# Two runs of 24 products per head pair instead of four of 12, and six further edits, in a Mamba-2 style layer on one core

## The chip, the cores and the metric

The program runs on one core of a Trainium2 chip. The metric is the device time of one execution in microseconds (us). Engines: PE (TensorE, products; PEld is its weight load), DVE (VectorE), ACT (ScalarE), POOL (GpSimd) and SP (SyncE, which issues the transfers).

## The reference, cut to what matters

x has 1024 tokens of 512 numbers. It is normalized, and two branches work on it:

```
xn = layernorm(x)
proj = xn @ in_proj_w.T                  # gate 8192 | x 8192, B 1024, C 1024 | dt 128
xBC = silu(causal_conv4(xBC) + conv_b)   # 4 taps along the tokens
# 128 heads of 64 channels, 8 groups; B and C (128 numbers) are shared by the 16 heads of a group
dt = softplus(dt + dt_bias);  dA = -exp(A_log) * dt
y_intra = (C B^T * decay * dt) x         # inside a chunk of tokens
states  = sum of dt * decay_to_end * B x # one state (64 x 128) per chunk and head
prev    = running: decay * prev + states # over the chunks, in order
y = y_intra + (C * exp(cum)) prev + D * x
g = y * silu(gate);  g = g * rsqrt(mean(g^2) over a group + eps) * norm_w
s = g @ out_w.T                          # 8192 -> 512
ffn = xn @ W_base.T + b + LoRA experts (top 2 of 8, rank 16)
out = x + s * silu(ffn)
```

The reference cuts the tokens into chunks of 32; the recurrence is the same for any chunk length, and the kernel takes 128.

## The kernel before

All in float32. A large product is made as three float32r products of high and low parts (hi·hi, hi·lo, lo·hi, `split_terms`), each 128x128 by 512 columns. So a projection of a 128-channel tile over 512 tokens (half h of the 1024) is 4 slices x 3 = 12 products: `project(g, n, h)`, line L880 of the profile. Small products (scores, states, intra, inter) and transposes are plain float32 with 128 columns; one shows in the profile as one or two records.

The prologue normalizes x, turns it to channels by tokens (xnT_hi, xnT_lo), computes dt and its cumulative sums, the ffn branch (its factor goes to HBM, ffn_factor), and the first projections. The mixer then loops over the 8 groups. A group has a tile for B, one for C, and 8 head pairs p, each with an x tile and a gate tile. Every engine has its own written order, and semaphores (`need`, `did`) tie them; there is no planner. While a pair is worked on, PE projects the tiles of the next one, so the small products stand between projections. For a pair p inside a group PE's order is

```
intra(p-1, 0), intra(p-1, 1), inter(p-1, 0)
turn_x(p, 0), project(4+2p, 0)            # x tile of the next pair
inter(p-1, 1), turn_x(p, 1), project(4+2p, 1)
states(p, 0), project(5+2p, 0)            # gate tile of the next pair
states(p, 1), project(5+2p, 1)
```

In it turn_x (L951) transposes half of the pair's x tile; DVE's `xdt_` (L1290) multiplies it by dt, and POOL's `xdl_` by the decay; states (L965) makes the chunk states from that; DVE's `carry` (L1303 copy, L1309 steps) runs them over the chunks into `prev`, seven steps for half 0 and six for half 1, each on the one before; intra (L976) and inter (L987) make the two parts of y; DVE's `combine` (L1324, L1329, L1332) adds them; DVE's `decayed_scores` (L1318) makes the weights of half 0 of the next intra from ACT's decays, POOL makes those of half 1. The x tile of the next pair goes through ACT's `take` (L1064), DVE's `convolve` (three operations, L1251), ACT's tanh (L1069) and DVE's `silu` (L1269); the gate tile through ACT's tanh and DVE's `silu_gate` (L1274).

The transposes of both halves, xdt_ and the states of both halves use one PSUM bank, bank 3, one after another. Two lines tie this, in turn_x:

```
if h: need(pe, xdt_done, g, 2 * p + 1)
else: need(pe, state_step, g, 13 * p)     # for p > 0; pair 0 waits for the scores
```

so turn_x(p, 0) waits for all 13 steps of carry(p-1, 0) and carry(p-1, 1), and turn_x(p, 1) for xdt_(p, 0). States(p, 0) waits for xdt_(p, 1), states(p, 1) for carry(p, 0).

After the eighth pair the output products of the group (L902, 24 for each of 8 token chunks) are made while the next group begins. Their weights' low parts are made by `low_out` (L1343) and the low parts of g by `low_first` and `low_g`. For the last group, `output_front` makes the first 12 of the 24 products of two chunks early, in pair 7. At the end the sum is multiplied by the ffn factor on DVE (L1455), x is added on POOL (the last chunk on DVE, L1460), and each chunk is stored; the factor and x are loaded chunk by chunk.

Of the kernel before, what the change touches and what calls it, by code (L numbers as in the profile page):

```python
# [12 lines left out]
P = 128  # L13
# [31 lines left out]
def prologue(nc, d, xnh, xnl, c, w, stored, cpar_early):  # L45

    with ExitStack() as ctx:  # L47
# [12 lines left out]
        rstd = sb("rstd", [P, NC])  # L60
        wdt, wdth, wdtl = sb("wdt", [P, KT * P]), sb("wdth", [P, KT * P], F32R), sb("wdtl", [P, KT * P], F32R)
# [37 lines left out]
        s_stat, s_ve, s_rstd, s_xn = sem("stat"), sem("ve_s"), sem("rstd_s"), sem("xn")  # L99
# [21 lines left out]
                 + [("base", m, FF_BANKS[m]) for m in range(4)]  # L121
                 + [("hT", f, f) for f in range(2)]
                 + [("T", 0, 4), ("T", 1, 5)]
# [52 lines left out]
        def _(pool):  # L176
# [12 lines left out]
            for b in range(2):  # L189
                hb = slice(b * NC // 2, (b + 1) * NC // 2)  # L190
                pool.wait_ge(s_ve, b + 1)
                pool.tensor_tensor(rstd[:, hb], ve[:, hb], mhalf[:, hb], ALU.pow).then_inc(s_rstd, 1)
            for n, (lo, raw, hi) in enumerate(((wral, wra, wrah), (wbl, wb, wbh))):
                pool.wait_ge(s_hi, n + 2)
                pool.tensor_tensor(lo[:, :], raw[:, :], hi[:, :], ALU.subtract).then_inc(s_lo, 1)
# [21 lines left out]
        def _(pe):  # L217
# [11 lines left out]
            def x_(m):  # L229
                if m == 0:  # L230
                    pe.wait_ge(s_const, 2)
                pe.wait_ge(s_xn, m + 1)
                return turn(bank("x", m), [xin[:, m, k * P:(k + 1) * P] for k in range(KT)])

            def dt_(h):

                if h == 0:
                    pe.wait_ge(s_lo, 1)
                    pe.wait_ge(s_xl, NC)
# [65 lines left out]
        def _(act):  # L305
# [4 lines left out]
            hi(0, wdth, wdt, s_wd)  # L310
            for m in range(NC):
                made(act, "x", m)
# [5 lines left out]
            def tanh(m):  # L318
# [3 lines left out]
                act.activation(th[:, m % 2, :], ff[:, m, :], ACT.Tanh, scale=0.5).then_inc(s_th, 1)  # L322
# [26 lines left out]
            act.mul(c["cpar"][:, :, :], c["cpar"][:, :, :], 0.5).then_inc(s_half, 1)  # L349
            act.wait_ge(s_dv, 4)  # L350
# [22 lines left out]
            tanh_conv(1)  # L373
            ahead(3)
            for f in range(2):
                made(act, "hT", f)
                act.copy(hwT[:, f * HALF:(f + 1) * HALF], bank("hT", f)).then_inc(s_hw, 1)
            for m in range(NC):
# [3 lines left out]
        def _(dve):  # L382
# [17 lines left out]
            for m in range(NC):  # L400
                dve.wait_ge(s_rstd, 1 + 2 * m // NC)
                dve.tensor_scalar(xin[:, m, :], xin[:, m, :], mv[:, m, 0:1], rstd[:, m:m + 1],
                                  ALU.subtract, ALU.mult).then_inc(s_xn, 1)
            for m in range(NC):
# [91 lines left out]
            def take_ffn(m):  # L496
                made(dve, "ffn", m)
                dve.tensor_tensor(ff[:, m, :], bank("ffn", m), bb[:, :], ALU.add).then_inc(s_ff, 1)
# [7 lines left out]
            dve.wait_ge(s_bt, 32)  # L506
# [17 lines left out]
def mixer(nc, d, xnh, xnl, c, w, stored, cpar_early):  # L524

    with ExitStack() as ctx:
# [15 lines left out]
        cpar_b, cpar = c["cpar_b"], c["cpar"]  # L542
        dn = sb("dn", [P, 2, NP])
# [52 lines left out]
        fin_in = [sem("fin_in0"), sem("fin_in1")]  # L596
        fin_mul, fin_add = sem("fin_mul"), sem("fin_add")
# [32 lines left out]
        FRONT = 4  # L630
# [23 lines left out]
        def front_high(m):  # L654
            return wh[:, 0, :] if m else gh[:, 0:FRONT * P]
# [17 lines left out]
        def _(sp):  # L673
# [11 lines left out]
            def group(g, first, last=False):  # L685
# [9 lines left out]
                if first:  # L695
                    sp.wait_ge(const[0], 1)
# [6 lines left out]
                             .broadcast_to([P, NC, GH])).then_inc(sc_in[0], 16)  # L703
                for h in range(2):
                    load_cum(g, 0, h)
                sp.dma_start(dn[:, :, :], d["dn"][g]).then_inc(dn_in[0], 16)
# [24 lines left out]
            group(G - 1, False, True)  # L731
            for m in range(NC):

                if m == 0:
                    need(sp, y_done, G, 0)
                    need(sp, x_turned, G, 0)
                if m >= 2:
                    sp.wait_ge(fin_add[0], m - 1)
                sp.dma_start(xc[:, 0, sl(m % 2)], d["g2"][m]).then_inc(fin_in[m % 2][0], 16)
                sp.dma_start(xc[:, 1, sl(m % 2)], d["x"][m]).then_inc(fin_in[m % 2][0], 16)  # L740
                if m >= 1:
                    sp.wait_ge(fin_add[0], m)
                    sp.dma_start(d["out"][m - 1], th[:, sl((m - 1) % 2)]).then_inc(fin_st[(m - 1) % 2][0], 16)
            sp.wait_ge(fin_add[0], NC)
            sp.dma_start(d["out"][NC - 1], th[:, sl((NC - 1) % 2)]).then_inc(fin_st[(NC - 1) % 2][0], 16)
# [5 lines left out]
        def _(pool):  # L751
# [55 lines left out]
            def group(g, first, last=False):  # L807
# [10 lines left out]
                for p in range(NP):  # L818
# [9 lines left out]
                    decayed_scores(g, p, 1)  # L828
                    if p + 1 == NP:
# [9 lines left out]
                    if 2 <= p < 2 + OW_OWN:  # L839
                        low_out(g, p - 2)  # L840
                    if last and p + 2 == NP:
                        low_front(g, 0)
                        low_front(g, 1)

# [5 lines left out]
            add_sq(G, NP - 1, 1, 1)  # L850
            norm(G, 1)
            for m in range(NC - 1):
                pool.wait_ge(fin_mul[0], m + 1)
                if m >= 2:
                    pool.wait_ge(fin_st[m % 2][0], 16 * (m // 2))
                pool.tensor_tensor(th[:, sl(m % 2)], acc[:, sl(m % 2)], xc[:, 1, sl(m % 2)], ALU.add)\
                    .then_inc(fin_add[0], 1)
# [690 lines left out]
```

## Time and profile before

| | |
|---|---|
| time, median of 3 runs | 1676.08 us (1676.04 to 1677.58) |
| time of the profiled execution | 1676.49 us |
| its span, first to last instruction | 1674.8 us |
| mean granted clock of TensorE | 0.999 |
| busy: PE, PEld | 98%, 82% |
| busy: DVE, ACT, POOL | 81%, 70%, 59% |

Busy shares are means over stages with different limits. The granted clock is a share of 2.4 GHz. PE's records are pipelined: a product's duration overlaps the next, so a step's cost is read from start to start. A row's "x12" is the number of instructions merged in it; what stands in brackets is idle time of the engine just before, and what ended it.

### The profile page before, as it was taken

Reading aid. Unit: us, or ns where it says so; the run is one execution under the profiler, and the core shown is the slowest. Engines: PE = TensorE matmul, PEld = TensorE weight load, DVE = VectorE, ACT = ScalarE, POOL = GpSimd, SP = SyncE. Lnnn points to the kernel's source line nnn. Section 1 sums busy time; section 2 is a strip of 40 time slices with the busy share of each in tenths; the row PEclk is TensorE's granted clock in tenths of the full one; section 3 lists DMA queues with packets and bytes.
Section 4 is the critical chain, followed back from the end, with each engine's and each line's share of the span. In section 5 each row is a group of like instructions: output and inputs, shape, how many; then the busy total and the mean of one; then the engine's idle time right before and its main releaser. Section 6 shows DMA issues by size and latency. Waiting matters only on the chain.

```text
span 1674.8 us, 28895 instructions
## 1 busy us (share of the span) xinstructions
PE 1639.5 (98%) x9960; PEld 1378.3 (82%) x9960; DVE 1359.0 (81%) x2232; ACT 1170.1 (70%) x2449; POOL 982.9 (59%) x733
## 2 busy tenths in 40 slices
PE   6999999999999999999999999999999999999988
PEld 5778888888888888888888888888888888888876
DVE  6769995899849998499976998589984999849994
ACT  4278973799638994499826896379963899449980
POOL 4047871588516883178813786158851688318872
PEclk9999999999999999999999999999999999999999
DMA  3152221322122221223113222132212222122204
GB/s 127 60 205 89 83 63 33 124 98 90 52 78 88 87 83 39 101 83 101 51 39 120 89 96 68 36 107 95 89 52 82 89 82 84 39 101 95 83 29 148
DMA packets 78625, 140.58 MB, mean 84 GB/s; under 512 B 18320, under 2 KB 20368, under 8 KB 77328
## 3 DMA queue, kind: packets, MB, share of 16 engines
q1 hardware_dynamic: 78480, 138.73, 25.0%
q8 instruction: 81, 1.33, 0.3%
q14 instruction: 64, 0.52, 0.1%
HBM read 132.41 MB, written 6.30 MB: 83 GB/s over the span
## 4 chain that ended last, share of the span: by engine, by line
PE 87%; DVE 4%; issue 2%; POOL 1%; DMA 1%; ACT 1%; SPq 0%; DVEq 0%; POOLq 0%; ACTq 0%
PE ps L880 45%; PE ps L902 18%; PE ps L976 7%; PE ps L987 6%; PE ps L965 6%; PE ps L951 3%; DVE ow_r L1343 1%; PE ps L889 1%; PE ps L933 1%; DVE gT_r L1348 1%; DMA cb<-cum_rows 0%; PE ps L939 0%; DVE ps L1329 0%; DVE prev L1309 0%; DVE acc L1251 0%
## 5 line engine op out<-in xcount | busy, mean ns | idle before, releaser
L880 PE MATMUL ps<-xnT_hi,wh 128*128 128x512 f32 x1128 | 463.1, 411 | 0.3 <-PEq L47 0.3
L880 PE MATMUL ps<-xnT_hi,wl 128*128 128x512 f32 x1128 | 443.0, 393 | 0.0
L880 PE MATMUL ps<-xnT_lo,wh 128*128 128x512 f32 x1128 | 441.3, 391 | 0.0
L1084 ACT ACTIVATE lm<-cb,sTg 128x128 f32<-128x128 f32 x1024 | 325.5, 391 | 118.5 <-PE ps L902 115.3
L762 POOL TENSOR_TENSOR xdl<-xdt,sTg 128x512 f32<-128x512 f32 x128 | 161.2, 1259 | 283.0 <-issue 206.1
L1251 DVE SCALAR_TENSOR_TENSOR acc<-ps,cpar,acc 128x1023 f32<-128x1023 f32 (+2 forms) x213 | 272.7, 1280 | 34.2 <-ACT acc L1064 29.1
L880 PEld LDWEIGHTS ps<-xnT_hi,wl 128*128 128x128 f32 x1128 | 211.7, 188 | 47.2
L756 POOL TENSOR_TENSOR wl<-wraw,wh 128x512 fp32r<-128x512 f32 x140 | 181.4, 1296 | 114.7 <-ACT wh L1057 114.7
L880 PEld LDWEIGHTS ps<-xnT_hi,wh 128*128 128x128 f32 x1128 | 212.6, 188 | 38.7 <-issue 1.9
L880 PEld LDWEIGHTS ps<-xnT_lo,wh 128*128 128x128 f32 x1128 | 212.8, 189 | 38.0
L786 POOL TENSOR_TENSOR sqa<-sqa,sqb 128x512 f32<-128x512 f32 x112 | 181.4, 1622 | 95.5 <-ACT sqb L1097 95.5
L770 POOL TENSOR_TENSOR lm<-lm,sc 128x512 f32<-128x512 f32 x128 | 165.8, 1295 | 78.7 <-ACT lm L1092 77.6
L1309 DVE SCALAR_TENSOR_TENSOR prev<-prev,cdecg,ps 128x64 f32<-128x64 f32 x768 | 181.0, 277 | 24.0 <-PE ps L965 12.7
L1069 ACT ACTIVATE th<-acc 128x1024 f32<-128x1024 f32 x78 | 82.6, 1059 | 164.1 <-DVE acc L1251 164.1
L777 POOL TENSOR_TENSOR gT<-y,zb 128x512 f32<-128x512 f32 x120 | 183.3, 1528 | 1.7 <-DVE y L1332 1.7
L1090 ACT ACTIVATE e<-cb 64x512 f32<-64x512 f32 x256 | 159.8, 624 | 7.6 <-DVE ps L1329 4.4
L1092 ACT ACTIVATE lm<-lm 128x512 f32<-128x512 f32 x256 | 160.2, 626 | 3.1
L1318 DVE TENSOR_TENSOR lm<-lm,sc 128x512 f32<-128x512 f32 x128 | 150.2, 1212 | 0.5 <-ACT lm L1092 0.5
L1064 ACT ACTIVATE acc<-ps,cpar 128x512 f32<-128x512 f32 x142 | 108.3, 768 | 46.5 <-PE ps L880 32.7
L987 PEld LDWEIGHTS ps<-ct,prev 128*128 128x128 f32 x896 | 115.0, 191 | 16.9 <-issue 10.9
L965 PEld LDWEIGHTS ps<-xdl,btok 128*128 128x128 f32 x896 | 118.9, 191 | 11.3 <-issue 1.8
L976 PEld LDWEIGHTS ps<-lm,xdt 128*64 128x64 f32 x2048 | 110.3, 137 | 21.7 <-issue 19.7
(208 smaller groups left out, 3069.5 us busy)
## 6 DMA issues: line engine op xcount, KB each, us to landing
cb<-cum_rows SPq DMA_DIRECT2D x128, 512.0 KB, 3.8
wraw<-wt_in SPq DMA_DIRECT2D x144, 256.0 KB, 3.4
ow<-owt_in SPq DMA_DIRECT2D x8, 2048.0 KB, 7.6
xin<-x_in SPq DMA_DIRECT2D x8, 256.0 KB, 4.4
ffn_factor<-ff SPq DMA_DIRECT2D x8, 256.0 KB, 2.0
xc<-ffn_factor SPq DMA_DIRECT2D x8, 256.0 KB, 2.8
xc<-x_in SPq DMA_DIRECT2D x8, 256.0 KB, 3.0
out<-th SPq DMA_DIRECT2D x8, 256.0 KB, 2.0
```

The costliest lines, as they stand in the source:

```text
L756: did(pool.tensor_tensor(wl[:, n % 3, :], wraw[:, n % 2, :], wh[:, n % 3, :], ALU.subtract), w_lo)
L770: did(pool.tensor_tensor(lm[:, 2 + a, :], lm[:, 2 + a, :], sc[:, sl(1)], ALU.mult), m_done_pool)
L777: did(pool.tensor_tensor(gT[:, p, sl(h)], y[:, h, :], zb[:, p % 2, sl(h)], ALU.mult), gated)
L786: i = pool.tensor_tensor(sqa[:, sl(h)], sqa[:, sl(h)], sqb[:, h, :], ALU.add)
L880: mm = pe.matmul(bank(proj_bank(n, h)), wt[:, n % 3, k * P:(k + 1) * P], xt[:, k, sl(h)], start=i == 0, stop=i == 3 * KT - 1)
L902: mm = pe.matmul(out_bank(m, last), gt, wt, start=p == 0 and i == 0, stop=p == NP - 1 and i == 2)
L965: mm = pe.matmul(bank(3)[:, chunk(c)], btok[:, cc], xdl[:, cc], start=True, stop=True)
L976: mm = pe.matmul(bank(INTRA_BANK[h])[a * HP:(a + 1) * HP, chunk(c)], xdt[:, (h * CH + c) * CS + a * HP:(h * CH + c) * CS + (a + 1) * HP], ...
L987: mm = pe.matmul(bank(7)[:, chunk(c)], prev[:, cc - 1, :], ct[:, chunk(cc)], start=True, stop=True)
L1084: i = act.activation(lm[:, 2 * h + a, chunk(c)], cb[:, a, chunk(cc)], ACT.Relu, bias=sT[:, 0, cc, 2 * p + a:2 * p + a + 1], scale=-1.0)
L1251: did(dve.scalar_tensor_tensor(acc[:, k:], proj_banks(n)[:, 0:L - k], par[:, K - 1 - k:K - k], acc[:, k:], ALU.mult, ALU.add), conv)
L1309: did(dve.scalar_tensor_tensor(prev[:, cc, w], prev[:, cc - 1, w], cdec[:, cc, 2 * p + a:2 * p + a + 1], bank(3)[:, c * CS + a * HP:c * CS ...
```

## The change

In the pair loop, PE's two projections of a tile stand in one run of 24 products, and states(p, 1) is moved behind the second run, ahead of the intra products of the next loop step. DVE makes xdt_(p, 1) ahead of combine(p-1, 1), and carry(p, 1) as the last step of the loop body:

```diff
 # PE, pair loop
                     if p:
+                        states(g, p - 1, 1)
                         intra(g, p - 1, 0)
                         intra(g, p - 1, 1)
                         inter(g, p - 1, 0)
                     turn_x(g, p, 0)
                     if more or not last:
                         project(g, 4 + 2 * p, 0)
-                    if p:
-                        inter(g, p - 1, 1)
-                    turn_x(g, p, 1)
-                    if more or not last:
                         project(g, 4 + 2 * p, 1)
                     else:
                         output_front(g, 0)
+                    turn_x(g, p, 1)
+                    if p:
+                        inter(g, p - 1, 1)
                     states(g, p, 0)
                     if last and not more:
                         output_front(g, 1)
                     if more or not last:
                         project(g, 5 + 2 * p, 0)
-                    states(g, p, 1)
                     if not more:
+                        states(g, p, 1)
+                        if last:
+                            output_front(g, 2)
                         intra(g, p, 0)
                     if more or not last:
                         project(g, 5 + 2 * p, 1)
 # DVE, pair loop
                     xdt_(g, p, 0)
                     if p:
                         silu_gate(g, p, 1)
+                    xdt_(g, p, 1)
                     if p:
                         combine(g, p - 1, 1)
-                    xdt_(g, p, 1)
+                    if last and not more:
+                        carry(g, p, 0)
                     decayed_scores(g, p, 0)
                     decayed_scores(g, p, 1)
-                    carry(g, p, 0)
+                    if more or not last:
+                        carry(g, p, 0)
                     if more:
                         convolve(g, 3 + p)
-                    carry(g, p, 1)
-                    if more:
                         silu(g, 3 + p)
                         silu_gate(g, p + 1, 0)
+                    carry(g, p, 1)
```

The other edits:

- Prologue, normalizing: ACT normalizes chunks 0 to 3 of x (scale rstd, bias −mean·rstd, the product by POOL), between its copies of the turned chunks; DVE normalizes chunks 4 to 7, between its low parts. The first dt half waits for four low parts and no longer for eight.
- Prologue, ffn: base 3 is made behind the turned LoRA parts, ACT's second conv tanh behind their copies; the bias is halved once by ACT, and DVE's take_ffn computes 0.5·ps + bias.
- SP, group head: the wait for POOL's clearing of oacc ahead of the token scalars' load is gone, and dn is loaded ahead of the cumulative sums.
- Scores: DVE takes half 1 first, and turn_x(0, 0) waits for one of the two, not for both.
- low_out of the last weight tile moves from the group's end to the next group's head, behind low_first; in the last group low_out of tile 5 stands ahead of combine(7, 0).
- The end: front tiles of four chunks instead of two (12 products each; the third and fourth behind states(7, 1) and intra(7, 1)), and the factor and x loaded by two large transfers into the place of xnT, which is free by then:

```diff
-        FRONT = 4
+        FRONT, FRONTS = 4, 4
 # SP
+            need(sp, projected, G - 1, 2 * NT)
+            sp.dma_start(g2_end, d["g2"].rearrange("m p f -> p m f")).then_inc(fin_in[0], 16)
+            sp.dma_start(x_end, d["x"].rearrange("m p f -> p m f")).then_inc(fin_in[0], 16)
 # POOL: rest(m), three ahead of norm(G, 1), five behind it
+                pool.tensor_tensor(oacc[:, m, :], oacc[:, m, :], g2_end[:, m, :], ALU.mult).then_inc(fin_rest[0], 1)
+                pool.wait_ge(fin_rest[0], 2 * m + 1)
+                pool.tensor_tensor(oacc[:, m, :], oacc[:, m, :], x_end[:, m, :], ALU.add).then_inc(fin_rest[0], 1)
 # DVE, for each chunk m
+                did(dve.scalar_tensor_tensor(acc[:, sl(m % 2)], out_bank(m, True), rs[:, m:m + 1], g2_end[:, m, :],
+                                             ALU.mult, ALU.mult), out_added)
...
+                dve.tensor_tensor(th[:, sl(m % 2)], acc[:, sl(m % 2)], oacc[:, m, :], ALU.add).then_inc(fin_add[0], 1)
```

## Rows read from the trace of the kernel before

**Rows 1.** The chain that ended last, share of the span by engine.
```profile
PE 87%; DVE 4%; issue 2%; POOL 1%; DMA 1%; ACT 1%; SPq 0%; DVEq 0%; POOLq 0%; ACTq 0%
```

**Rows 2.** Busy us by stretch: span, PE, PEld, DVE, ACT, POOL, PEclk, DMA, GB/s.
```profile
711.00:728.00 17.00, 17.00 (x117) 14.54 (x117) 15.98 (x30) 14.19 (x32) 11.18 (x9) 1.00 0.22 77
```

**Rows 3.** PE's timeline in one pair of the third group: start, us, what.
```profile
544.63 1.97 PE L976 MATMUL ps<-lm,xdt 128*64 128x128 f32 x32
...
547.29 0.60 PE L951 MATMUL ps<-ident,xc 128*128 128x128 f32 x4
547.65 0.48 PE L880 MATMUL ps<-xnT_hi,wh 128*128 128x512 f32 x1
...
550.49 1.05 PE L987 MATMUL ps<-ct,prev 128*128 128x128 f32 x8
551.38 0.60 PE L951 MATMUL ps<-ident,xc 128*128 128x128 f32 x4
...
561.75 0.44 PE L976 MATMUL ps<-lm,xdt 128*64 128x128 f32 x4
```

**Rows 4.** DVE's timeline in the same pair.
```profile
545.49 1.22 DVE L1269 SCALAR_TENSOR_TENSOR xc<-th,acc 128x1024 f32<-128x1024 f32 x1
546.63 0.68 DVE L1274 SCALAR_TENSOR_TENSOR zb<-zb,ps 128x512 f32<-128x512 f32 x1
547.23 0.74 DVE L1324 SCALAR_TENSOR_TENSOR y<-xc,dn,ps 128x512 f32<-128x512 f32 x1
547.88 0.56 DVE L1329 TENSOR_TENSOR ps<-ps,e 128x384 f32<-128x384 f32 x1
...
551.58 0.70 DVE L1329 TENSOR_TENSOR ps<-ps,e 128x512 f32<-128x512 f32 x1 [0.69 <-PE ps L987]
...
552.92 0.68 DVE L1290 TENSOR_TENSOR xdt<-ps,sTg 128x512 f32<-128x512 f32 x1
553.52 2.37 DVE L1318 TENSOR_TENSOR lm<-lm,sc 128x512 f32<-128x512 f32 x2
555.81 0.28 DVE L1303 COPY prev<-ps 128x128 f32<-128x128 f32 x1
...
557.53 3.91 DVE L1251 SCALAR_TENSOR_TENSOR acc<-ps,cpar,acc 128x1023 f32<-128x1023 f32 x3
561.36 1.48 DVE L1309 SCALAR_TENSOR_TENSOR prev<-prev,cdecg,ps 128x64 f32<-128x64 f32 x6
```

**Rows 5.** The chain in order of time, one run of 24: start, us, what.
```profile
659.28 5.49 PE ps L880 x24
```

**Rows 6.** DVE's timeline at a group's head, where tanh is waited for.
```profile
649.88 1.22 DVE L1269 SCALAR_TENSOR_TENSOR xdt<-th,acc 128x1024 f32<-128x1024 f32 x1 [1.13 <-ACT th L1069]
```

**Rows 7.** Timelines of PE and DVE around a change of group.
```profile
615.80 0.64 PE L951 MATMUL ps<-ident,xc 128*128 128x128 f32 x4
...
626.80 0.83 PE L965 MATMUL ps<-xdl,btok 128*128 128x128 f32 x6
...
687.02 0.75 DVE L1363 SCALAR_TENSOR_TENSOR oacc<-ps,rs,oacc 128x512 f32<-128x512 f32 x1 [4.80 <-PE ps L902]
...
695.13 0.63 PE L951 MATMUL ps<-ident,xc 128*128 128x128 f32 x4
...
711.38 0.60 PE L951 MATMUL ps<-ident,xc 128*128 128x128 f32 x4
```

**Rows 8.** PE's timeline, its first products.
```profile
12.26 2.15 PE L226 MATMUL ps<-ident,xin 128*128 128x128 f32 x9 [12.26 <-DVE xin L402]
```

**Rows 9.** Busy us by stretch, in the prologue and at the end.
```profile
18.00:20.00 2.00, 0.00 (x0) 0.00 (x0) 2.00 (x4) 2.00 (x3) 1.12 (x1) 1.00 0.00 0
1620.00:1630.00 10.00, 6.52 (x41) 4.58 (x41) 9.96 (x12) 4.43 (x8) 6.68 (x5) 1.00 0.01 2
1668.00:1670.00 2.00, 0.00 (x0) 0.00 (x0) 0.07 (x1) 0.00 (x0) 0.76 (x1) 1.00 0.90 292
1670.00:1672.00 2.00, 0.00 (x0) 0.00 (x0) 1.12 (x2) 0.00 (x0) 0.00 (x0) 0.70 0.44 167
```

More of the change, by code:

```diff
@@ L120, in prologue @@
                  + [("proj", 0, 0), ("proj", 1, 1), ("proj", 2, 4), ("proj", 3, 5)]
-                 + [("base", m, FF_BANKS[m]) for m in range(4)]
+                 + [("base", m, FF_BANKS[m]) for m in range(3)]
                  + [("hT", f, f) for f in range(2)]
+                 + [("base", 3, FF_BANKS[3])]
                  + [("T", 0, 4), ("T", 1, 5)]
@@ L399, in _ @@
                 dve.tensor_scalar(ve[:, hb], mv[:, hb, 1], EPS, None, ALU.add).then_inc(s_ve, 1)
[L400 to L404, printed above, removed]
+                if b == 0:
+                    dve.tensor_scalar(shift[:, hb], mv[:, hb, 0], -1.0, None, ALU.mult).then_inc(s_ve, 1)
+            for m in range(NC // 2):
+                lo_part(dve, m)
+                dve.wait_ge(s_rstd, 3)
+                n = m + NC // 2
+                dve.tensor_scalar(xin[:, n, :], xin[:, n, :], mv[:, n, 0:1], rstd[:, n:n + 1],
+                                  ALU.subtract, ALU.mult).then_inc(s_xn[1], 1)
+            for m in range(NC // 2, NC):
                 lo_part(dve, m)
@@ L828, in group @@
                     decayed_scores(g, p, 1)
+                    if last and p + 1 == NP:
+                        low_front(g, 3)
                     if p + 1 == NP:
@@ L840, in group @@
                         low_out(g, p - 2)
+                    if last and p + 3 == NP:
+                        low_front(g, 0)
                     if last and p + 2 == NP:
-                        low_front(g, 0)
                         low_front(g, 1)
+                        low_front(g, 2)
             group(0, True)
@@ L924, in output @@
                     need(pe, out_added, g, m - 3)
-                did(output_tiles(g, m, last, range(FRONT if last and m < 2 else 0, NP)), out_made)
+                did(output_tiles(g, m, last, range(FRONT if last and m < FRONTS else 0, NP)), out_made)
             def score(g, h):
@@ L1190, in group @@
                         decays(g, p, 0, 1)
+                    if last and p + 1 == NP:
+                        high_front(g, 3)
                     if not more and not last:
@@ L1198, in group @@
                     decays(g, p, 1, 1)
+                    if last and p + 3 == NP:
+                        high_front(g, 0)
                     if last and p + 2 == NP:
-                        high_front(g, 0)
                         high_front(g, 1)
+                        high_front(g, 2)
                     if p:
@@ L1233, in _ @@
             group(G - 1, False, True)
-            high_g(G, 1, 1, FRONT)
-            high_g(G, 2, 1)
-            high_g(G, 3, 1)
+            for m in range(1, FRONTS):
+                high_g(G, m, 1, FRONT)
             square(G, NP - 1, 1, 1)
@@ L1375, in group @@
                     low_first(g, slice(NP - 1, NP), 2, 1)
+                    low_out(g - 1, NP - 1)
                     low_g(g, 1, 1)
```

123 lines of the change are left out of this document (67 added, 56 removed).

## The prediction

> **What bounds the kernel now.** I read the chain of work that ended last first: TensorE's products (PE) are 87% of it, and "issue", where nothing visible is waited for, is 2% [rows 1]. So before the change only something that makes PE shorter, or that makes it wait, moves the time. The busy time by stretch shows how it stands inside the head pairs, the inner loop that the change reorders: in 17 us PE is busy for all 17.00, at a granted clock of 1.00, and VectorE (DVE) for 15.98 [rows 2]. DVE is therefore a second engine almost as full as the first, and I read its timeline as closely as PE's. PE repeats every 561.75 − 544.63 = 17.12 us [rows 3]. DVE has in that time one pause, 0.69 us, so some 16.4 us of work [rows 4]. With eight groups of eight pairs, 0.1 us in a pair is about 6 us in the end.
>
> **The switches saved.** A run of 12 products takes 2.84 us from its first start to the start of what follows [rows 3]; 24 in one run take 5.49 on the chain [rows 5], two separate ones would be 5.68. Each of the two joins in a pair saves 0.1 to 0.2 us, so PE alone could repeat every 16.8 to 16.9 us. If nothing waited, that is 11 to 20 us over 64 pairs. It is a gain only if PE stays the engine that sets the pace.
>
> **What the move does to the order between PE and DVE.** This is the step on which my forecast rests. The transposes of the next pair, turn_x(p, 0), wait for state_step 13p: every step of carry(p−1, ·), because both use bank 3. That wait is not in the diff. In DVE's new list carry(p, 1) is the last step of the loop body, behind convolve, silu and silu_gate. And turn_x(p, 1) now stands behind the whole run of 24, no longer behind one run of 12. So a closed ring arises, in which each step needs the one before it, by data or by its engine's order: end of carry(p−1, 1) → turn_x(p, 0) → 24 products → turn_x(p, 1) → xdt_(p, 1) → combine(p−1, 1) → both decayed_scores → carry(p, 0) → convolve → (ScalarE's tanh) → silu → silu_gate → carry(p, 1). Its length, start to start:
>
> turn_x(p, 0) 0.36 (547.65 − 547.29) [rows 3]. The 24 products: 2.84 with the switch, and about 2.75, half of 5.49, for the second twelve: 5.6 [rows 3, 5]. turn_x(p, 1) until DVE can begin: 0.60, the whole duration of the four transposes [rows 3]; that its end is seen within some 0.05 us I take from DVE's pause, which ended 0.04 us after the product it waited for (550.49 + 1.05 against 551.58) [rows 3, 4]. PE's part is 6.6.
>
> On DVE [rows 4]: xdt_(p, 1) 0.60 (553.52 − 552.92); combine 0.65 (547.88 − 547.23) and 1.34 (552.92 − 551.58), which is 1.99; decayed_scores 2.29 (555.81 − 553.52); carry(p, 0) 1.72 (557.53 − 555.81); convolve 3.91; the wait for tanh, which carry(p, 1) covers today and which the new order lays bare: 1.13, as at the two places of a group where it is bare already [rows 6]; silu 1.14 (546.63 − 545.49); silu_gate 0.60 (547.23 − 546.63); carry(p, 1) 1.48. Together 14.86. The ring is 6.6 + 14.9 = 21.5 us, against 17.12 now: +4.4 us for each pair that closes it.
>
> Why it costs nothing today: the same ring before holds turn_x, 12 products, inter, turn_x, then xdt_, decayed_scores, carry, convolve and carry. From 547.29 to the start of xdt_ at 552.92 and on to the end of carry at 561.36 + 1.48 = 562.84 that is 15.6 us with combine's waiting in it, and the next turn_x starts 17.12 after the first, at 564.41 [rows 3, 4]. It has 1.6 us to spare, and silu, silu_gate and tanh stand outside it. The change makes PE's part 6.6 where xdt_ starts 5.6 us after turn_x today (552.92 − 547.29), puts the 1.99 of combine behind xdt_, and puts 1.13 + 1.14 + 0.60 = 2.9 us of wait and work ahead of carry(p, 1): 15.6 + 1.0 + 2.0 + 2.9 = 21.5, the same length.
>
> Bounds: decayed_scores is the loosest term, twice 0.68 us at the least (xdt_, also 512 elements) and 2.37 at most, its own duration [rows 4]; the run is between 5.49 and 5.68. So the ring is between 20.4 and 21.7. I take 21.5, since every term but those stood at its value in this very stretch.
>
> **Sum over a group.** Pairs 1 to 6 close the ring fully: six times 4.4 is 26.3. In pair 0 nothing of combine is in it, 21.5 − 2.0 = 19.5 from turn_x(0, 0) to turn_x(1, 0), against 711.38 − 695.13 = 16.25 now [rows 7]: +3.2. In pair 7 there is no convolve; the second states wait for carry(7, 0), which ends 6.6 + 0.6 + 2.0 + 2.3 + 1.7 = 13.2 after turn_x(7, 0), where they start 626.80 − 615.80 = 11.0 after it today [rows 7]: +2.2. A group of the first seven is longer by 31.7: 222 us. In the last group pair 7 has its own order (carry ahead of decayed_scores), so it gives 29.5. Together +251. What comes between the groups stays as it is: PE's output products are ordered as before, and DVE, which would bring a lag along, pauses there for PE, once for 4.80 us [rows 7].
>
> **The other edits.** (1) The prologue: ScalarE normalizes half of the chunks and the first dt half starts on half of them. PE's first transposes wait 12.26 us for DVE today [rows 8]; the gain lies between 0 and the 4 or so us of that in which DVE normalizes and splits; I take −3. (2) SP no longer waits for the clearing of oacc before the scalars' load: between 0 and −4, −2 taken, one time. (3) At the end two more front tiles, 24 products, 5.5 us [rows 5], go into time in which PE idles: of 1620 to 1630 it is busy for 6.52 [rows 9]. The final factors come by two large loads and GpSimd multiplies and adds ahead, so that the last chunk needs two DVE steps; today PE's last products end before 1668 and the span runs to 1674.8 [rows 9]. Between 0 and −13, −9 taken. The loads are hidden under the last pair; bare they would cost some microseconds, once. (4) dn ahead of cum, the first scores the other way round, low_out of the last tile, the halved bias, base 3 behind hT: nothing, because each moves a fraction of a microsecond on an engine that has idle time there; bare, under 1 us a group. Sum of the edits: −14.
>
> **The clock.** The ring leaves PE with 16.9 of 21.5 us, a pause of about 4.6 us in each pair. From 18 to 20 us PE did nothing and the granted clock read 1.00; after the last product it read 1.00 to 1670 and 0.70 from 1670 to 1672 [rows 9]. So pauses of this length may be where the clock falls from 2.4 to 1.2 GHz, and the run of 24 right after the pause lies in the ring. The bounds are 0 and 5.6 us (the run at half rate) a pair. I take 0.3, nearer to nothing, as no pause of a pair is certain to bring it: 55 pairs, +16. The Trainium skill ("TensorE: Matmul & The Clock Gate", "What's actually happening") says that the throttled clock is the default and that activity releases it; the fall after the last product agrees.
>
> **The sum:** 1676.5 (the profiled execution, 0.4 above the median of the three runs, so no correction) + 251 − 14 + 16 = about 1930 us.
>
> **Rivals.** First, the clock falls in every pair and stays low for a quarter of the run: 1.5 us more a pair, 55 × 1.5 = 82, instead of 16: 1996; with half of the run lost 2065. For it: the pause comes back regularly and sits ahead of the run. Against it: the stretch of the prologue without products, in which it read 1.00. The skill's rule of no idle gaps between bursts (same page, "Why this matters for your kernels") speaks for this case, and so against the change.
>
> Second, the ring isn't closed as I read it and only the tanh is laid bare: DVE has 16.4 + 1.13 = 17.5 us of work and wait against 17.12, +0.4 a pair, 24 in all, less 14: 1687. For it: DVE is the fuller engine there. Against it: the wait of turn_x on the whole of carry.
>
> Third, on the other side: PE stays the bound and the change does what it says. It gains 0.18 a pair, 11 to 12 us, and the 14 of the edits: 1650. It decides at one place, the first transposes of a pair: carry(p, 1) would have to be done within the 2.7 us (547.29 − 544.63) [rows 3] that the intra and first inter products give it, which needs DVE to reach carry, 1.48 us, before convolve has ended. The order written in the change lets it start 2.9 us after that.
>
> **Chances.** The forecast's ring with a clock that mostly holds, 1870 to 1965: 0.66, which is its own range. The clock falls in most pairs, 1965 to 2070: 0.19. A ring in part hidden, 1687 (the second rival) to 1870: 0.08. Faster, the third rival: 0.06; no change: 0.01. The range 1850 to 2040 leaves out what is under 1850 (some 0.14) and the end of the clock's case (0.04). Slower by over 0.2%, about what a measurement of this kernel can tell, is 0.66 + 0.19 + 0.08 = 0.93.
>
> **What would show it.** Right: PE pauses of 4 to 5 us in front of turn_x(p, 0) in pairs 1 to 7, released by carry's last step; DVE pauses of about 3.7 us in front of xdt_(p, 1) (6.6 less combine, xdt_ and silu_gate, 2.9) and of 1.13 in front of silu; a pair of 21.5 us; PE's share near 85%. Wrong: a pair of about 16.9 us with PE full, or pauses in front of states(p, 0) only. The granted clock inside the pairs tells the first rival from the forecast.

## The result: 22% slower, above the range

The changed kernel takes 2045.74 us (median of 4 runs, 2045.47 to 2046.33), the kernel before 1676.06 beside it (4 runs, 1675.84 to 1677.58): a ratio of 1.22, 95% interval 1.2181 to 1.222. Slower was forecast, by the ring that was forecast; the time lies 5.7 us above the top of the range and 116 above the number.

| | before | after | forecast |
|---|---|---|---|
| span of the profiled execution, us | 1674.8 | 2044.6 | |
| first turn_x(0, 0) | 98.18 | 97.20 | −5 (edits 1 and 2) |
| turn_x(0, 0) to turn_x(1, 0) | 16.25 (18.01 in the first group) | 19.38 | 19.5 |
| the same, pairs 1 to 6 | 17.12 | 23.2 to 24.0 | 21.5, and 0.3 for the clock |
| turn_x(7, 0) to the next group's turn_x(0, 0) | 79.35 | 84.16 | 81.6 |
| last turn_x(7, 0) to the end | 67.16 | 64.67 | −9 (edit 3) |

The chain that ended last, of the changed kernel. PE's share has fallen from 87% [rows 1] to 48%, and DVE carries a third: the chain now goes from one engine to the other and back.

```profile
PE 48%; DVE 34%; issue 7%; ACT 4%; POOL 2%; DVEq 0%; ACTq 0%; POOLq 0%
```

The waits of the changed kernel: who waited for what, us in total, times, longest. The first is the pause in front of turn_x(p, 0), once for each of the 56 pairs that follow a pair (4.15 us in 48 of them, 1.95 in the first of each group, turn_x(1, 0)); the second stands in front of states(7, 1); the third is DVE in front of xdt_; the fourth the bare tanh. All four were forecast.

```profile
PE ps L980 <- DVE prev L1344: 214.6, 56, 4.2
PE ps L994 <- DVE prev L1344: 14.9, 7, 2.1
...
DVE xdt L1325 <- PE ps L980: 365.6, 64, 6.3
...
DVE xc L1304 <- ACT th L1101: 64.0, 57, 1.1
```

One pair on PE, in the third group of the changed kernel, to be read beside [rows 3]:

```profile
727.29 1.09 PE L980 MATMUL ps<-ident,xc 128*128 128x128 f32 x4 [4.15 <-DVE prev L1344]
728.03 0.78 PE L906 MATMUL ps<-xnT_hi_r,wh 128*128 128x512 f32 x1
...
730.74 0.63 PE L906 MATMUL ps<-xnT_hi_r,wh 128*128 128x512 f32 x1
731.17 0.63 PE L906 MATMUL ps<-xnT_lo_r,wh 128*128 128x512 f32 x1
...
734.37 0.39 PE L906 MATMUL ps<-xnT_lo_r,wh 128*128 128x512 f32 x1
734.59 0.39 PE L906 MATMUL ps<-xnT_hi_r,wl 128*128 128x512 f32 x1
...
735.51 0.60 PE L980 MATMUL ps<-ident,xc 128*128 128x128 f32 x4
...
743.42 0.83 PE L994 MATMUL ps<-xdl,btok 128*128 128x128 f32 x6
...
746.08 0.94 PE L1016 MATMUL ps<-ct,prev 128*128 128x128 f32 x6
751.17 1.09 PE L980 MATMUL ps<-ident,xc 128*128 128x128 f32 x4 [4.16 <-DVE prev L1344]
```

The order is the one in the diff: the joined run of 24 up to 743.42, the second states there, the intra products, inter at 746.08, then a pause of 4.16 us. The run of 24 after it takes 735.51 − 728.03 = 7.48 us instead of the 5.49 of [rows 5]: its first products follow each other every 0.43 us (730.74 to 731.17), its last every 0.22 (734.37 to 734.59). The transposes ahead of it take 0.74 us to the next start instead of 0.36.

The same pair on DVE, beside [rows 4]. From xdt_(p, 1) at 736.14 to the end of carry(p, 1) at 749.54 + 1.48 = 751.02 there is no idle time but the 1.12 us for tanh: 14.88 us, where the sum of the forecast had 14.86.

```profile
736.14 0.69 DVE L1325 TENSOR_TENSOR xdt<-ps,sTg 128x512 f32<-128x512 f32 x1 [6.08 <-PE ps L980]
...
738.74 2.39 DVE L1353 TENSOR_TENSOR lm<-lm,sc 128x512 f32<-128x512 f32 x2
...
742.77 3.91 DVE L1286 SCALAR_TENSOR_TENSOR acc<-ps,cpar,acc 128x1023 f32<-128x1023 f32 x3
747.80 1.22 DVE L1304 SCALAR_TENSOR_TENSOR xc<-th,acc 128x1024 f32<-128x1024 f32 x1 [1.12 <-ACT th L1101]
...
749.54 1.48 DVE L1344 SCALAR_TENSOR_TENSOR prev<-prev,cdecg,ps 128x64 f32<-128x64 f32 x6
```

The granted clock through that pair, in the columns of [rows 2] (after the stretch: its length, busy us of PE, PEld, DVE, ACT and POOL, the clock, the DMA share, GB/s):

```profile
727.30:729.00 1.70, 1.70 (x6) 1.54 (x7) 1.67 (x4) 1.68 (x6) 1.45 (x2) 0.50 0.30 37
...
731.00:732.00 1.00, 1.00 (x3) 0.73 (x3) 0.00 (x0) 0.91 (x2) 1.00 (x2) 0.50 0.01 2
732.00:733.00 1.00, 1.00 (x6) 0.80 (x5) 0.00 (x0) 0.04 (x1) 1.00 (x1) 0.94 0.00 0
733.00:735.00 2.00, 2.00 (x10) 1.68 (x9) 0.00 (x0) 1.90 (x5) 0.08 (x1) 1.00 0.75 233
747.00:749.00 2.00, 0.01 (x1) 0.00 (x0) 1.20 (x2) 2.00 (x4) 0.64 (x1) 1.00 0.07 12
749.00:751.17 2.17, 0.00 (x1) 0.03 (x1) 2.10 (x9) 2.17 (x5) 2.17 (x2) 0.54 0.00 0
727.29:751.17 23.88, 19.72 (x117) 16.62 (x117) 16.36 (x30) 16.26 (x36) 14.74 (x12) 0.86 0.23 68
```

The reader is to see two things here. At 749 to 751, late in the pause, the clock has already gone to 0.54: PE had done nothing since inter's end. And at 727.3 to 732, PE is busy without a gap at 0.50, which is 1.2 of 2.4 GHz, until it changes back between 732 and 733. The transfers don't explain the slow products: at 731 to 732 the DMA share is 0.01 and the clock 0.50, at 733 to 735 the share is 0.75 and the products run at full pace.

### The profile page after: what moved, and what is told of

Same layout as the page of the kernel before. It is cut to its first block, busy times and chain, and to the rows that moved or that the text cites. A ratio compares the mean times of both kernels' runs of the same rounds, so it can differ in the third digit from the quotient of the medians.

```text
span 2044.6 us, 28899 instructions
## 1 busy us (share of the span) xinstructions
PE 1781.6 (87%) x9960; PEld 1484.8 (73%) x9960; DVE 1364.2 (67%) x2228; ACT 1188.0 (58%) x2456; POOL 994.4 (49%) x745
## 3 DMA queue, kind: packets, MB, share of 16 engines
q1 hardware_dynamic: 78256, 138.73, 21.1%
## 4 chain that ended last, share of the span: by engine, by line
PE 48%; DVE 34%; issue 7%; ACT 4%; POOL 2%; DVEq 0%; ACTq 0%; POOLq 0%
PE ps L906 26%; PE ps L928 16%; DVE acc L1286 10%; DVE prev L1344 7%; DVE lm L1353 6%; PE ps L980 4%; ACT th L1101 3%; DVE xc L1304 3%; DVE y L1359 2%; DVE zb L1309 2%; DVE ps L1364 2%; POOL sqa L801 1%; DVE ow_r L1378 1%; PE ps L962 1%; PE ps L915 1%
## 5 line engine op out<-in xcount | busy, mean ns | idle before, releaser
L906 PE MATMUL ps<-xnT_hi_r,wh 128*128 128x512 f32 x1128 | 498.9, 442 | 0.3 <-PEq L47 0.3
L906 PE MATMUL ps<-xnT_hi_r,wl 128*128 128x512 f32 x1128 | 478.0, 424 | 0.0
L906 PE MATMUL ps<-xnT_lo_r,wh 128*128 128x512 f32 x1128 | 477.6, 423 | 0.0
L1325 DVE TENSOR_TENSOR xdt<-ps,sTg 128x512 f32<-128x512 f32 x128 | 87.7, 685 | 365.6 <-PE ps L980 365.6
L980 PE MATMUL ps<-ident,xc 128*128 128x128 f32 x512 | 98.8, 327 | 214.7 <-DVE prev L1344 214.6
L906 PEld LDWEIGHTS ps<-xnT_hi_r,wh 128*128 128x128 f32 x1128 | 241.1, 214 | 50.9 <-issue 1.9
L906 PEld LDWEIGHTS ps<-xnT_lo_r,wh 128*128 128x128 f32 x1128 | 240.0, 213 | 49.5
L906 PEld LDWEIGHTS ps<-xnT_hi_r,wl 128*128 128x128 f32 x1128 | 234.6, 208 | 55.6
L980 PEld LDWEIGHTS ps<-ident,xc 128*128 128x128 f32 x512 | 71.3, 166 | 233.5 <-issue 225.4
L785 POOL TENSOR_TENSOR lm<-lm,sc 128x512 f32<-128x512 f32 x128 | 193.2, 1512 | 14.1 <-ACT lm L1124 14.1
```

What stands on the lines that cost most here:

```text
L785: did(pool.tensor_tensor(lm[:, 2 + a, :], lm[:, 2 + a, :], sc[:, sl(1)], ALU.mult), m_done_pool)
L906: mm = pe.matmul(bank(proj_bank(n, h)), wt[:, n % 3, k * P:(k + 1) * P], xt[:, k, sl(h)], start=i == 0, stop=i == 3 * KT - 1)
L980: mm = pe.transpose(bank(3)[:, chunk(c)], xc[:, p % 2, chunk(h * CH + c)], ident[:, :])
```

## The experiments

The theory after the result: the ring is as forecast, 21.5 us, and each pause in front of turn_x(p, 0) also costs the clock, some 2.3 us (1.98 in the run and 0.38 in the transposes). Its rivals: that the run of 24 is slow behind turn_x for a reason of its own, with the pause a bystander; that the move of carry is the lesser part, and the order of PE's list already loses by itself; and that one of the six other edits has a share. Every run is timed beside the kernel before on the same chip.

**Fill the pause.** 16 products that nobody needs, behind inter(p, 0), into a part of a bank that is free then. The work left in the pair is the same; PE only isn't idle.

```diff
                     mm = pe.matmul(bank(7)[:, chunk(c)], prev[:, cc - 1, :], ct[:, chunk(cc)], start=True, stop=True)
+                if h == 0 and p + 1 < NP:
+                    for _ in range(16):
+                        mm = pe.matmul(bank(7)[:, chunk(0)], ct[:, chunk(0)], ident[:, :], start=True, stop=True)
                 did(mm, y_inter)
```

> This kernel is the changed one with 16 products more, of 128 columns and without use, behind each inter(p, 0) of pairs 0 to 6, into a part of bank 7 that is written anew before it is read; the outputs stay the reference's. They take some 3.4 us and lie in the 4.15 us pause ahead of turn_x. Theory (the ring of waits, lengthened by the clock that falls in its pause): with PE busy in the pause the granted clock of the pairs stays at 1.00, turn_x and the 24 products take 0.36 + 5.6 instead of 0.74 + 7.5 us, a pair takes 21.6 instead of 23.9 us, and the time is 2046 - 56 x 2.25 = about 1920 us. Rival (the run is slow for another reason, its length or what shares its banks and buffers): 7.5 us stay, and the time is 2046 us or more. Rival (the pause does not matter, any added product lengthens the ring): over 2100 us.

Measured: 1940.87 us (2 runs, 1937.49 to 1944.24), ratio 1.1571, 1.1522 to 1.162. More work on PE, and 105 us less than the changed kernel. PE's timeline at one pair of this kernel, and, in the columns of [rows 2], two stretches around the end of another group:

```profile
709.35 3.74 PE L1019 MATMUL ps<-ident,ct 128*128 128x128 f32 x32
713.67 0.63 PE L980 MATMUL ps<-ident,xc 128*128 128x128 f32 x4 [0.58 <-DVE prev L1347]
714.05 0.48 PE L906 MATMUL ps<-xnT_hi_r,wh 128*128 128x512 f32 x1
...
719.59 0.60 PE L980 MATMUL ps<-ident,xc 128*128 128x128 f32 x4
```

```profile
961.00:963.00 2.00, 2.00 (x22) 1.58 (x22) 1.07 (x5) 2.00 (x4) 1.41 (x2) 0.86 0.04 8
963.00:965.00 2.00, 2.00 (x7) 1.60 (x6) 2.00 (x4) 1.29 (x3) 2.00 (x2) 0.50 0.00 0
```

The pause is 0.58 us, the transposes take 0.38 and the run of 24 takes 719.59 − 714.05 = 5.54. The pairs are 21.58 to 21.61 us: that is the ring alone, forecast as 21.5. DVE waits 3.8 us in front of xdt_(p, 1), the 3.7 of the forecast. So the pause takes the clock, and the clock makes the run slow; a run that is slow for a reason of its own is out. The total is 21 above what was expected, in two places. In pair 0 the filler is longer than the pause that it fills (20.83 us instead of 19.38: 1.45 × 8 = 12 us). And in pair 7, where there is no filler, a wait of 2.1 us in front of states(7, 1) takes the clock now, as the second fence shows (0.50 with PE busy): some 1.5 us in six of the seven changes of group, 9 together. In the first group it doesn't, and there the stretch from turn_x(7, 0) to the next group is the ring's alone, 81.84 us:

```profile
247.65:329.49 81.84, 79.10 (x404) 65.04 (x405) 50.73 (x66) 37.11 (x70) 24.54 (x18) 1.00 0.18 58
```

**carry(p, 1) ahead of silu**, all else as changed: the first suspect in DVE's list.

```diff
                     if more:
                         convolve(g, 3 + p)
+                    carry(g, p, 1)
+                    if more:
                         silu(g, 3 + p)
                         silu_gate(g, p + 1, 0)
-                    carry(g, p, 1)
```

> This is the changed kernel with carry(p, 1) put back behind convolve, ahead of silu and silu_gate, on DVE alone; PE keeps its two runs of 24. Theory (ring through DVE's list): silu 1.14, silu_gate 0.60 and the bare wait for tanh 1.13 leave the ring, which is then 6.6 + 11.9 = 18.5 us; PE's pause ahead of turn_x shrinks to 1.6 us, the clock stays at 1.00, and with pair 0 (+0.4 us) and pair 7 (+2.3 us) a group is 11 to 12 us longer than before the change: about 1760 us. Rival (PE's order alone costs it, DVE's does not): 2000 us or more stay. Rival (the late carry is all there is): 1660 to 1680 us, as before.

Measured: 1854.66 us (2 runs), ratio 1.1057, 1.1025 to 1.1089: 191 us less than the changed kernel, but 95 more than expected. The waits of this kernel name what was missed:

```profile
PE ps L980 <- DVE xc L1304: 107.7, 48, 2.3
```

turn_x(p, 0) turns the tile that silu makes, so it waits for silu as well as for carry. I had written of the ring before that silu, silu_gate and tanh stand outside it. Silu does not: the ring before is 15.6 + 1.14 = 16.7 us of 17.12, with 0.4 us to spare and not 1.6. In the changed order silu stands ahead of carry anyway, so the sum of 21.5 was not touched; in this experiment it was, 18.5 + 1.14 = 19.6, and 29 of the 48 inner pairs take 19.7. The other 19 take 21.1 to 21.4, as these two stretches, one pair each in the columns of [rows 2], show:

```profile
560.72:580.42 19.70, 17.46 (x116) 14.87 (x116) 16.25 (x30) 14.41 (x32) 11.15 (x9) 1.00 0.19 67
...
600.14:621.29 21.15, 18.88 (x116) 16.00 (x117) 16.27 (x30) 16.06 (x36) 14.95 (x12) 0.93 0.22 75
```

The granted clock is 1.00 in the one and 0.93 in the other, and PE is busy 1.42 us longer for the same 116 records. So a pause of 2.2 to 2.3 us takes the clock in some of the pairs: it stands in front of pairs 2 to 7, and 19 of the 40 pairs 2 to 6 are slow; no pair 1 is, with a pause of at most 0.1 us in front of it.

**That kernel, with the pause filled.** Eight products behind inter(p, 0), in the same way as above.

> The kernel with carry(p, 1) ahead of silu, whose pairs took 19.72 us where the clock held and 21.1 to 21.3 where it fell (19 of 48), with 8 products of 128 columns more behind each inter(p, 0) of pairs 0 to 6, 1.7 us without use in a pause of 2.0 to 2.3 us; the outputs stay the reference's. Theory (the pause brings the fall): all pairs take 19.7 us, and the time is 1855 - 19 x 1.55 + 3 (pair 0, whose pause is shorter) = about 1828 us. Rival (the two lengths are two phases of the waits and not the clock): some pairs stay at 21.1 to 21.3 us and the time at 1855 us.

Measured: 1833.72 us (2 runs), ratio 1.0935, 1.0913 to 1.0956, and no inner pair of 21: all take 19.7 to 19.8, with a pause of 0.5 us.

```profile
PE ps L980 <- DVE xc L1307: 22.2, 48, 0.5
```

Pair 0 pays the filler again, 1.5 × 8 = 12 us; without that, the clock is worth some 33 us to the kernel above. The number expected was 1828.

**The first run split as before, everything else as changed.** turn_x(p, 1) stands behind 12 products again.

```diff
                         project(g, 4 + 2 * p, 0)
+                    if p:
+                        inter(g, p - 1, 1)
+                    turn_x(g, p, 1)
+                    if more or not last:
                         project(g, 4 + 2 * p, 1)
                     else:
                         output_front(g, 0)
-                    turn_x(g, p, 1)
-                    if p:
-                        inter(g, p - 1, 1)
```

> This is the changed kernel with the first run alone split again: project(4+2p, 0), inter(p-1, 1), turn_x(p, 1), project(4+2p, 1), as before; DVE's list stays as changed, with carry(p, 1) last. Theory: PE's part of the ring is 0.36 + 2.84 + 0.89 + 0.63 = 4.7 us instead of 6.6, DVE's 14.9 stays: 19.6 us a pair, with a pause of 2.6 us ahead of turn_x. If the clock holds in that pause, a group is 15.7 us longer than before the change and the time about 1795 us; if it falls as in the changed kernel, at most 2.3 us a pair more, about 1920 us. Rival (the run of 24 as such is what costs): 1670 to 1690 us.

Measured: 1855.67 us (2 runs), ratio 1.1063, 1.1031 to 1.1095. The pairs that keep the clock are at 19.76, where 19.6 was expected; 24 of the 40 pairs 2 to 6 are at 21.1 to 21.4, with the clock at 0.90 to 0.93 behind pauses of 2.5 us. No pair 1 is slow, behind pauses of 1.25 us (1.63 in the first group). One pair of either kind, in the columns of [rows 2]:

```profile
558.73:578.49 19.76, 17.27 (x117) 14.84 (x117) 16.35 (x30) 15.14 (x32) 13.00 (x10) 1.00 0.20 67
578.49:599.84 21.35, 18.86 (x116) 16.02 (x117) 16.34 (x30) 16.25 (x36) 13.30 (x10) 0.91 0.22 74
```

So taking back the run of 24 ahead of turn_x(p, 1), or the late carry, is worth about 1.9 us a pair at full clock (21.6 to 19.7 either way).

**The decayed scores early.** PE's list stays as changed, with its two runs of 24. On DVE both decayed_scores go ahead of xdt_(p, 1), into its long wait, and carry(p, 1) ahead of silu.

```diff
+                    if p == 0:
+                        need(dve, s_out, g, 2)
+                    decayed_scores(g, p, 0)
+                    decayed_scores(g, p, 1)
                     xdt_(g, p, 1)
                     if p:
                         combine(g, p - 1, 1)
-                    if last and not more:
-                        carry(g, p, 0)
-                    decayed_scores(g, p, 0)
-                    decayed_scores(g, p, 1)
-                    if more or not last:
-                        carry(g, p, 0)
+                    carry(g, p, 0)
                     if more:
                         convolve(g, 3 + p)
+                    carry(g, p, 1)
+                    if more:
                         silu(g, 3 + p)
                         silu_gate(g, p + 1, 0)
-                    carry(g, p, 1)
```

> The changed kernel with its PE order untouched, two runs of 24; only DVE's pair loop differs: both decayed_scores ahead of xdt_(p, 1), where DVE pauses for the run of 24, and carry(p, 1) ahead of silu, which hides tanh. Theory: 2.3 us of decayed_scores and 1.13 of tanh leave the ring: 6.6 + 0.6 + 2.0 + 1.7 + 3.8 + 1.4 + 1.1 = 17.3 us, some 0.7 more where ACT's decays come late, so 17.9 to 18.3 us a pair; PE's pause is about 1.2 us, the clock mostly holds, and the time is 1715 to 1740 us, 1790 at most if it falls in half of the pairs. Rival (PE's order costs it, whatever DVE does): 1850 us as in the other run with carry moved.

Measured: 1749.86 us (2 runs), ratio 1.0437, 1.0418 to 1.0456; pairs 3 to 6 take 18.8 us instead of 17.9 to 18.3, pairs 1 and 2 take 17.4 and 18.2. A line of DVE and the first wait of PE in this kernel:

```profile
574.55 1.62 DVE L1353 TENSOR_TENSOR lm<-lm,sc 128x512 f32<-128x512 f32 x1 [1.32 <-ACT lm L1124]
```

```profile
PE ps L994 <- DVE xdt L1325: 57.4, 48, 2.8
```

Four fifths of the loss (296 of 370 us, the clock's part among them, at a granted clock of 0.998) are back with PE's list as changed: most of it lay in how DVE's list stands to PE's, not in PE's list alone. What stays is a new wait. The second decayed_scores comes too early for ScalarE's decays (1.32 us of wait), xdt_(p, 1) stands behind it, and PE's wait moves from turn_x to states(p, 0).

**The second join alone**, with DVE's list and the first run as before: only states(p, 1) behind the 24 of the second run (beside the six other edits). PE's edit is that of the split above; DVE's list is:

```diff
-                    xdt_(g, p, 1)
                     if p:
                         combine(g, p - 1, 1)
+                    xdt_(g, p, 1)
...
                         convolve(g, 3 + p)
+                    carry(g, p, 1)
+                    if more:
                         silu(g, 3 + p)
                         silu_gate(g, p + 1, 0)
-                    carry(g, p, 1)
```

> The six edits, DVE's pair loop of before, and of PE's pair loop only the second join: project(5+2p) as one run of 24 with states(p, 1) behind it, ahead of the next intra; the first projection stays split. Theory: the ring from turn_x(p, 0) to the next holds 12 products, not 24, and is about 17.0 us with silu in it, because states(p, 1) comes some 0.3 us later; PE needs 17.03: one switch of 0.09 us a pair less, 5 to 6 us in all if the ring stays under it, so 1664 to 1670 us, with the granted clock at 1.00. Rival (any joined run costs as the changed kernel does): over 1750 us.

Measured: 1718.65 us (5 runs, 1715.56 to 1719.59), ratio 1.0244, 1.023 to 1.0258. A miss: a small gain was expected, and it loses 51 us against the six edits without it (below). The pairs are 18.16 us (17.92 in pair 1), which makes 48 of the 51. PE, DVE and POOL of this kernel, at the end of one pair:

```profile
577.08 0.66 PE L980 MATMUL ps<-ident,xc 128*128 128x128 f32 x4 [0.85 <-DVE xc L1305]
```

```profile
573.50 1.49 DVE L1345 SCALAR_TENSOR_TENSOR prev<-prev,cdecg,ps 128x64 f32<-128x64 f32 x6 [0.52 <-PE ps L994]
574.90 2.12 DVE L1305 SCALAR_TENSOR_TENSOR xc<-th,acc 128x1024 f32<-128x1024 f32 x1
```

```profile
574.67 1.27 POOL L801 TENSOR_TENSOR sqa<-sqa,sqb 128x512 f32<-128x512 f32 x1 [1.78 <-ACT sqb L1130]
```

carry(p, 1) waits 0.52 us for the states that now come later. That uses up the 0.4 us which the ring before had to spare; and by coming later silu meets an add of POOL that began 0.23 us ahead of it. It takes 2.12 us instead of 1.22, and ends 577.02 − 575.94 = 1.08 us after POOL's add, about what it takes alone. 0.5 + 0.9 − 0.4 = 1.0 us a pair is what was measured (18.16 − 17.12).

**That add later.** The kernel above, with POOL's second add of squares moved one pair on, behind its first step there.

```diff
 # POOL, pair loop
                     xdl_(g, p, 0)
+                    if p >= 2:
+                        add_sq(g, p - 2, 1)
                     if p:
                         gate(g, p - 1, 0)
...
-                    if p:
+                    if p + 1 == NP:
                         add_sq(g, p - 1, 1)
```

> The kernel with the second join only, and on GpSimd alone the add of the squares of (p-1, 1) moved from the end of pair p to pair p+1, behind xdl_(p+1, 0). In the run before it silu took 2.12 us instead of 1.22, where this add, two inputs and the output in SBUF, had begun 0.23 us ahead of it. Theory (the two take one port in turn, and the later start of silu by half a microsecond put it behind the add): silu is back at 1.2 us, a pair takes 18.16 - 0.9 = 17.3 us, and the time is 1719 - 48 x 0.9 = about 1675 us. Rival (silu is long for another reason, as reading what carry writes): 2.1 us and 1719 us stay.

Measured: 1706.06 us (4 runs, 1705.2 to 1707.63), ratio 1.0175, 1.0158 to 1.0192: 12.6 us of the 51 come back, not the whole, and 9 of these in the pairs. In pairs 1 and 6, in which no operation of POOL runs beside silu, silu takes 1.22 us and the pair 17.26, the expected 17.3 (pair 6 of the last group 17.95); in pairs 2 to 5 POOL's next operation has moved into the place of the add, and they take 18.15 to 18.29. DVE in one pair of either kind, and POOL in the second:

```profile
534.93 1.22 DVE L1307 SCALAR_TENSOR_TENSOR xc<-th,acc 128x1024 f32<-128x1024 f32 x1
...
570.34 2.23 DVE L1307 SCALAR_TENSOR_TENSOR xc<-th,acc 128x1024 f32<-128x1024 f32 x1
```

```profile
570.22 1.27 POOL L807 TENSOR_TENSOR ow_r<-ow,owh 128x512 fp32r<-128x512 f32 x1
```

In the kernel before it is POOL that comes second, by 0.38 us, and it is the add that takes 1.98 us instead of 1.27, while silu has its 1.22:

```profile
562.75 1.22 DVE L1269 SCALAR_TENSOR_TENSOR xc<-th,acc 128x1024 f32<-128x1024 f32 x1
```

```profile
563.13 1.98 POOL L786 TENSOR_TENSOR sqa<-sqa,sqb 128x512 f32<-128x512 f32 x1 [1.23 <-ACT sqb L1097]
```

So the second join costs the wait for the states and the place in time that silu loses; the second part is shown by pairs 1 and 6 of this run, where the add was moved out of silu's way and 0.14 us of the 1.0 stays (17.26 − 17.12).

**The six other edits alone**: PE's and DVE's pair loops as before.

> This is the changed kernel with PE's and DVE's pair loops put back to the order before the change: the six other edits alone. In the changed kernel's trace the first turn_x starts at 97.2 us instead of 98.2, and the last stretch, from the last turn_x(7, 0) on, is 64.7 us instead of 67.2 although the clock costs it some 2.3. Theory: these edits are worth 1 + 4.8 = about 6 us, so 1670 us. Rival (what I predicted): 14 us, 1662 us. Rival (they give nothing or cost): 1676 us or more.

Measured: 1667.72 us (5 runs, 1667.05 to 1668.31), ratio 0.9947, 0.9934 to 0.9961. It is the fastest of all kernels here, 8.5 us below the kernel before on the same chip. Of the 9.5 us that the spans differ by (1674.8 to 1665.3), 1.3 lie ahead of the first turn_x(0, 0) (98.18 to 96.85; in the nine traces with these edits it starts at 96.1 to 97.6), 1.7 in the first pair of the first group (18.01 to 16.27) and 6.4 behind the last turn_x(7, 0). In that first pair DVE's xdt_ waits in the kernel before for a load; here it doesn't. This is the gain of the two edits on SP, which the runs don't tell apart:

```profile
101.41 0.69 DVE L1290 TENSOR_TENSOR xdt<-ps,sTg 128x512 f32<-128x512 f32 x1 [2.18 <-DMA dn<-dn_in]
```

The last turn_x(7, 0) in this kernel is

```profile
1604.52 0.66 PE L980 MATMUL ps<-ident,xc 128*128 128x128 f32 x4
```

1665.3 − 1604.5 = 60.8 us to the end, against 67.16.

## Why the forecast was right in direction and too low

**The failed step is the clock's term of the sum.** The forecast priced it at 0.3 us a pair, +16 in all, "nearer to nothing", between bounds of 0 and 5.6. Its reason was that "no pause of a pair is certain to bring it"; every pause brought it. It measured 1.6 us behind each of the 8 pauses of 1.95 us and 1.6 to 2.4 behind the 48 of 4.15. In pairs 1 to 6 it is 23.9 (in pair 1 and most of pair 2, 23.2) less the ring's 21.6, together 102 us. At the seven changes of group it is 84.15 less 81.84, together 16. In the last stretch it is 64.67 less the 59.8 of the kernel with the pauses filled, 5 us: that stretch holds a second fall, at 2005 us, and its granted clock is 0.92 where the other has 1.00 (the changed kernel, then the one with the pauses filled):

```profile
1979.93:2044.60 64.67, 58.16 (x284) 47.31 (x284) 45.11 (x60) 19.85 (x40) 46.90 (x32) 0.92 0.19 71
```

```profile
1882.72:1942.50 59.78, 54.32 (x284) 44.15 (x284) 44.05 (x60) 19.74 (x40) 47.20 (x32) 1.00 0.22 83
```

That is 123 us in all, where the forecast had 16. Filling the pauses gives the same from the other side: 1940.9 less the 12 and 9 that the filler and pair 7 cost it is 1920, 126 below the changed kernel. The case was there as the first rival, priced at 1.5 us a pair (1996), with half of the run lost at 2065; the result lies between those two, and its chance of 0.19 was too small. What went wrong in the weighing: the 1.00 from 18 to 20 us was set against the fall to 0.70 after the last product, both in [rows 9], as if they spoke of the same pause. The pause in the prologue of the kernel before was this one, on PE:

```profile
20.23 0.47 PE L221 MATMUL ps<-xnT_hi,wdth 128*128 128x512 f32 x1 [2.80 <-POOL wral L195]
```

It happened once and lasted 2.80 us, where the ring promised 4.6 in every pair. And the length of one pause is no safe measure, as the pauses of 1.95 us in the changed kernel show, all of which are followed by slow products:

```profile
608.83 0.72 PE L980 MATMUL ps<-ident,xc 128*128 128x128 f32 x4 [1.96 <-DVE prev L1344]
609.22 0.77 PE L906 MATMUL ps<-xnT_hi_r,wh 128*128 128x512 f32 x1
609.78 0.63 PE L906 MATMUL ps<-xnT_lo_r,wh 128*128 128x512 f32 x1
```

The only row on a longer rest was the fall at the end, and that was given too little weight. The Trainium skill ("TensorE: Matmul & The Clock Gate", "HAM oscillation — how this bites in real kernels") tells of a loop whose every iteration waits between bursts and so pays the way back to full clock in every iteration; the trace agrees, with 0.54 late in the pause, 0.50 in the first 4.7 us of work and 2.3 us lost in the pair shown.

**The ring held.** Forecast 21.5 us from turn_x(p, 0) to the next, 21.58 to 21.62 measured with the clock kept; DVE's part 14.86 and 14.88; the tanh 1.13 and 1.12; DVE's wait for xdt_ 3.7 forecast, 3.8 with the clock kept and 6.08 in the changed kernel, the difference being PE's slow clock. Pair 0: +3.2 and +3.1. Pair 7: +2.2 forecast and +2.5 with the clock kept (81.84 less 79.35). Pauses of 4 to 5 us released by carry's last step: 4.15, in 48 of the 56.

**The edits** are worth 8.5 us and not 14. The prologue and SP's edits give 1.3 and 1.7 instead of 5, the end 6.4 instead of 9. In the changed kernel the gain at the end is hidden: its last stretch is shorter by only 2.5, because the clock costs 5 there.

**A misreading without an effect on the sum:** silu belongs to the ring before. It made the slack of the kernel before 0.4 us and not 1.6, and the expectations of two experiments too low for that reason.

The sum again with the measured terms: 1676.5 + 251 + 123 = 2050.5, less 8.5, is 2042, and 2045.7 was measured. The 4 us left are about what the ring's 21.59 for 21.5 makes (0.09 in 48 pairs).

The rivals that PE stays the bound and that only the tanh is laid bare are both refuted by the wait for carry's last step itself, 1.95 to 4.15 us in every pair but pair 0. The parts of the change: with either the run of 24 ahead of turn_x(p, 1) or the late carry taken back the ring is 1.9 us shorter, and the clock falls in only 24 or 19 of the 48 inner pairs; with both it falls in all. The move of xdt_(p, 1) ahead of combine was not timed by itself.

## What to carry to other kernels

Two engines that are both almost full hang together by a closed ring of steps; write down that ring, with every wait of its first step (here the state and the tile that silu makes), before an order on either is changed, since a few tenths of a microsecond of slack may be all there is. Where a new order leaves TensorE waiting in every iteration, price the first work behind the wait at the half clock (here 4.7 us of work, at a cost of 2.3), unless rows show that waits of that length pass without a fall; one shorter wait that passed is no such row. And time small edits apart from a large one: the six here gained 8.5 us, hidden under a loss of 378.

## What the runs showed of the hardware

- TensorE's clock went to 1.2 GHz around pauses of 2 to 4 us, and the length of a pause alone didn't tell which: all 8 of 1.95 us and all 48 of 4.15 in the changed kernel cost time, but only 19 of 40 of 2.2 to 2.3 us with carry ahead of silu and 24 of 40 of 2.5 us with the first run split, and the one of 2.80 in the prologue before did not. The pauses of 0.5 us in the two kernels with filled pauses and of 1.25 us with the first run split cost none. The pair lost 1.3 to 1.6 us behind a short pause and up to 2.4 behind a long one. What decides it behind a given short pause stays open.
- A run of DVE's silu (two inputs in SBUF, 128x1024) and a two-input operation of POOL don't run side by side: whichever begins second ends about its own duration after the other. Silu takes 1.22 us alone or first and 2.12 to 2.26 when it is second by 0.1 to 0.2 us, 1.72 when it is second by 0.65; POOL's add takes 1.27 alone and 1.98 when it is second. The Trainium skill ("SBUF — State Buffer", "Who interferes with whom") says that such a pair contends for shared ports and that the one issued second blocks until the first is done; the trace agrees, with 1.08 us from the end of POOL's add to the end of silu and 565.11 − 563.97 = 1.14 us the other way round. With the second join alone a wait of 0.52 us on DVE put silu in the second place, and a pair lost 1.0 us.
